# Filler products in TensorE's last waits, an earlier output product, and fused key words and counts in an audio tower

**Profile.** One profiled execution on the slowest core, in us unless ns is written; L12 is line 12 of the kernel. 1 busy time (PEld: TensorE's weight loads), 2 busy tenths in 40 slices (PEclk: granted clock), 3 DMA queues, 4 the chain that ended last, 5 costly groups with the idle time before them and its releaser, 6 DMA issues.

```text
span 3864.9 us, 61530 instructions
## 1 busy us (share of the span) xinstructions
PE 3114.9 (81%) x20324; PEld 1878.1 (49%) x20324; DVE 2672.6 (69%) x12887; ACT 1369.0 (35%) x3570; POOL 2730.6 (71%) x2852
## 2 busy tenths in 40 slices
PE   7377888888888888888788888888888888887844
PEld 4134445454545545464554536455454645545533
DVE  4767757786877768686776768677676867767322
ACT  2123234333424333343434334343433434343413
POOL 0177677777777777777777777777777777777770
PEclk9689889898999989999998999989999989998855
DMA  3023233232323323242332324232232423223320
GB/s 87 13 60 102 69 82 95 61 111 60 109 70 91 88 69 104 61 118 61 93 85 74 105 54 119 60 95 84 75 104 54 118 60 97 74 74 97 107 54 9
DMA packets 139974, 309.16 MB, mean 80 GB/s; under 512 B 54700, under 2 KB 56748, under 8 KB 139270
## 3 DMA queue, kind: packets, MB, share of 16 engines
q0 software_dynamic: 91136, 186.83, 18.5%
q1 hardware_dynamic: 48518, 118.40, 9.9%
HBM read 304.04 MB, written 0.99 MB: 79 GB/s over the span
## 4 chain that ended last, share of the span: by engine, by line
POOL 60%; issue 20%; PE 9%; DVE 9%; ACT 2%; DMA 0%; SPq 0%; POOLq 0%; DVEq 0%; ACTq 0%
POOL rowbuf L1203 60%; PE psum L435 2%; DVE lw L637 1%; DVE kvn L643 1%; PE psum L1230 1%; DVE cr L896 0%; PE psum L1536 0%; DVE lw L839 0%; DVE i L835 0%; DVE qT L1269 0%; PE psum L1162 0%; DVE i L849 0%; DVE kT L1269 0%; PE psum L482 0%; PE psum L1507 0%
## 5 line engine op out<-in xcount | busy, mean ns | idle before, releaser
L1203 POOL DMA_INDIRECT rowbuf<-table,idxT x2848 | 2730.4, 959 | 1050.1 <-issue 866.4
L435 PE MATMUL psum<-half_sb 128*128 128x484 f16 x2494 | 672.5, 391 | 33.4 <-ACT pr L1033 25.0
L1526 PE MATMUL psum<-ranks,half_sb 128*128 128x512 f16 x512 | 204.4, 399 | 239.1 <-DVE qT L1269 117.0
L435 PEld LDWEIGHTS psum<-half_sb 128*128 128x128 f16 x2494 | 227.0, 102 | 318.0 <-issue 123.9
L1269 DVE SCALAR_TENSOR_TENSOR qT<-psum,actT 128x512 f32<-128x512 f32 x256 | 174.3, 681 | 196.0 <-ACT actT L1045 195.7
L1536 PE MATMUL psum<-qT,ring 128*128 128x242 f32 x1024 | 266.6, 385 | 0.0
L1536 PE MATMUL psum<-kT,ring 128*128 128x242 f32 x1024 | 262.0, 379 | 0.0
L1526 PEld LDWEIGHTS psum<-ranks,half_sb 128*128 128x128 f16 x512 | 49.5, 97 | 422.4 <-DVE qT L1269 241.2
L1045 ACT ACTIVATE sm<-psum 128x512 f32<-128x512 f32 x256 | 153.5, 600 | 265.1 <-PE psum L1522 265.1
L1230 PE MATMUL psum<-rowbuf,wmain 128*32 128x128 f32 x4608 | 187.6, 313 | 57.7 <-DMA rowbuf<-table,idxT 57.7
L1521 PE MATMUL psum<-score_hi,half_sb 128*128 128x512 f16 x512 | 201.2, 393 | 30.4 <-ACT actT L1045 29.8
(11 more groups left out here) (388 smaller groups left out, 6387.8 us busy)
## 6 DMA issues: line engine op xcount, KB each, us to landing
ring<-blocks SPq DMA_DIRECT2D x256, 384.0 KB
rowbuf<-table,idxT POOLq DMA_INDIRECT x2848
xwin<-x SPq DMA_DIRECT2D x32, 272.2 KB
xT_sb<-xT SPq DMA_DIRECT2D x32, 62.5 KB
const_sb<-const SPq DMA_DIRECT2D x1, 1227.0 KB
half_sb<-half SPq DMA_DIRECT2D x1, 1182.0 KB, 23.3
rowbuf<-lattice SPq DMA_DIRECT2D x1, 1024.0 KB, 15.7
out<-h SPq DMA_DIRECT2D x16, 60.5 KB
```

What stands on the lines that cost most here:

```text
L435: nc.tensor.matmul(ps[bank][:, 0:DENSE * T], half_of("sel"), half_of("sel", 0, DENSE * T), start=True, stop=True)
L1203: pool.indirect_dma_start(rowbuf[:, n % SLOTS, i], None, table, bass.IndirectOffsetOnAxis(ap=idxT[b % 2][:, at:at + 1], axis=0))\
L1526: nc.tensor.matmul(ps[5][:, 0:COLS], half_of("sel", 128 * j), ranks[:], start=True, stop=True)\
```

**Timings so far.**

- median of 3 runs: 3876.56 us (3870.14 to 3880.91)
- profiled execution, its own time: 3866.71 us
- its span: 3864.9 us
- mean granted TensorE clock: 0.897
- busy share of the span: TensorE 81%, VectorE 69%, ScalarE 35%, GpSimd 71%
- 3600 to 3650 us: TensorE busy, clock: 47.89 us of 50, 0.92
- 3700 to 3750 us: TensorE busy, clock: 15.05 us of 50, 0.50
- 3777.5 to 3864.9 us: TensorE, VectorE, ScalarE busy, clock: 43.35, 20.33, 26.19 us of 87.4; 0.50
- GpSimd's waits for indices: 167.4 us before its first gather, 15.7 us in two more places
- all matmuls of the line of the older fillers and of the rest that it shares (128x484, f16): 2,494, mean 391 ns

**Reference program.**

```python
# product keys: per token and head the 16 best of 16 x 16 sums, then a causal attention over the picked rows
scores, idx = jax.lax.top_k(sim, PK_TOPK)                      # 16 per half key
index = (idx0[..., :, None] + idx1[..., None, :]).reshape(...)
score = (scores[0][..., :, None] + scores[1][..., None, :]).reshape(...)
final_scores, pk_idx = jax.lax.top_k(score, FINAL_TOPK)
final_indices = jnp.take_along_axis(index, pk_idx, axis=-1)
k = jnp.einsum('bnhk,bnhkd->bnhd', softmax(final_scores), keys_table[ind])     # gathered rows
v = jnp.einsum('bnhk,bnhkd->bnhd', softmax(final_scores), values_table[ind])
attn = jax.nn.softmax(where(causal, einsum('bihd,bjhd->bhij', q, k), neg))
out = einsum('bhij,bjhd->bihd', attn, v).reshape(b, n, HEADS * DIM) @ Wo
...
# linear attention, two layer norms and a feed-forward (h = relu([x, msg] @ W1) @ W2), then:
weights = x @ wr + br                                          # capacity layer
_, idx = jax.lax.top_k(weights, k); sel_idx = idx[:, :k - 1]
y = (gelu(sel @ w1 + b1) @ w2 + b2) * w_sel
return x.at[sel_idx].add(y)
```

**Change tried.** In the turns behind the last sequence's front (17 and 18), TensorE now does `late_tensor(n)` ahead of its waits: n products of 484 columns whose result nobody reads, into a bank that the dense path used before. There are 3, 13 and 3 in each pair of heads, 18 ahead of each sum step (3 ahead of the last with rows), and those of the table `LATE` in the back slots; a wait ahead of turns 17 and 18 frees the bank. The output product of the heads, sixteen small matmuls behind the last pair, is split by pair: in the last turn of the heads the parts of the first three pairs are done while a later pair waits for its norm. VectorE packs the words of the second top-16 with the bit fields the other way round, in one operation fewer per tile, and the two sums of the capacity layer's counts are taken by the operation ahead of them (`accum_out`) in place of a reduction of their own.

```diff
+LATE = {1: 6, 2: 1, 4: 6, 6: 3, 7: 1, 9: 8, 11: 1, 14: 16, 15: 1, 16: 3}
...
-        self.back, self.of, self.warm = k >= 3, k - 3, 1 <= k < B
+        self.back, self.of, self.warm, self.late = k >= 3, k - 3, 1 <= k < B, k > B
...
+        def late_tensor(pe, seen, n):
+
+            for _ in range(n if seen.late else 0):
+                nc.tensor.matmul(ps[4][:, 0:2 * T], half_of("sel"), half_of("sel", 0, 2 * T), start=True, stop=True)
...
-            nc.vector.tensor_scalar(kbits[:, 1], bits, 127, 15, ALU.bitwise_and, ALU.logical_shift_left)\
-                .then_inc(s_dve, seen.one())
             own = ci[:, 0:GATHERED]
-            nc.vector.tensor_tensor(own, own, low, ALU.bitwise_or).then_inc(s_dve, seen.one())
+            nc.vector.scalar_tensor_tensor(own, own, 7, low, ALU.logical_shift_left, ALU.bitwise_or).then_inc(s_dve, seen.one())
...
-            nc.vector.tensor_tensor(kbits[:, 1], kbits[:, 1], own, ALU.bitwise_or).then_inc(s_dve, seen.one())
+            nc.vector.scalar_tensor_tensor(kbits[:, 1], bits, 127, own, ALU.bitwise_and, ALU.bitwise_or).then_inc(s_dve, seen.one())
...
                 if u < UNITS:
+                    late_tensor(pe, seen, 18 if u < UNITS - 1 else 3)
                     pe.wait_ge(fetched[(b * UNITS + u) % SLOTS], landed(b * UNITS + u))
...
-            nc.vector.tensor_tensor(b_sm[:, 1], b_sm[:, 0], own, ALU.mult).then_inc(s_dve, seen.one())
-            dve.wait_ge(s_dve, seen.steps)
-            nc.vector.tensor_reduce(cnt[:, t:t + 1], b_sm[:, 1], AX.X, ALU.add).then_inc(s_dve, seen.one())
+            nc.vector.scalar_tensor_tensor(b_sm[:, 1], b_sm[:, 0], 1.0, own, ALU.mult, ALU.mult, accum_out=cnt[:, t:t + 1])\
+                .then_inc(s_dve, seen.one())
...
-            nc.vector.scalar_tensor_tensor(b_sm[:, 1], b_sm[:, 0], cnt[:, t:t + 1], b_sm[:, 1], ALU.is_gt, ALU.add)\
-                .then_inc(s_dve, seen.one())
-            dve.wait_ge(s_dve, seen.steps)
-            nc.vector.tensor_reduce(cnt[:, 2 + t:3 + t], b_sm[:, 1], AX.X, ALU.add).then_inc(s_dve, seen.one())
+            nc.vector.scalar_tensor_tensor(b_sm[:, 1], b_sm[:, 0], cnt[:, t:t + 1], b_sm[:, 1], ALU.is_gt, ALU.add,
+                                           accum_out=cnt[:, 2 + t:3 + t]).then_inc(s_dve, seen.one())
...
                 if seen.heads:
+                    late_tensor(pe, seen, 3)
                     pe.wait_ge(s_m_copied, seen(s_m_copied))
...
                 if seen.heads:
+                    if n and seen.late:
+                        joined_tensor(n - 1)
+                    late_tensor(pe, seen, 13)
                     pe.wait_ge(s_m_norm, seen(s_m_norm))
...
                 if seen.heads:
+                    late_tensor(pe, seen, 3)
                     pe.wait_ge(s_m_pTc, seen(s_m_pTc))
...
-                for t in range(2):
-                    for p in range(H2 // 2):
-                        last = nc.tensor.matmul(ps[5][0:P, C * t:C * t + C], outT[:, p, tile(t)],
-                                                V("l2f_o")[:, C * p:C * p + C], start=p == 0, stop=p == H2 // 2 - 1)
+                for n in range(3 if seen.late else 0, 4):
+                    last = joined_tensor(n)
                 last.then_inc(s_m_out, 1)
+
+        def joined_tensor(n):
+
+            for t in range(2):
+                last = nc.tensor.matmul(ps[5][0:P, C * t:C * t + C], outT[:, PAIRS[n], tile(t)],
+                                        V("l2f_o")[:, C * PAIRS[n]:C * PAIRS[n] + C], start=n == 0 and t == 0, stop=n == 3,
+                                        skip_group_check=True)
+            return last
...
         def back_tensor(pe, seen, slot):
             if not seen.back or slot is None:
                 return
+            late_tensor(pe, seen, LATE.get(slot, 0))
...
                         placed_tensor(pe, seen)
+                        if k > B:
+                            pe.wait_ge(s_d_kept, B)
```

More of the change, by code:

```diff
@@ L101, in __init__ @@
         self.heads, self.dense, self.back, self.of, self.items, self.points = False, False, False, 0, 0, 0
-        self.warm = False
+        self.warm, self.late = False, False
     def __call__(self, sem, n=1):
@@ L941, in pick_vector @@
             upper, lower = best[:, 0].bitcast(u32), best[:, 1].bitcast(u32)
-            nc.vector.tensor_scalar(idxF[:].rearrange("p (h k) -> p h k", h=GATHERED), lower, ROWS_BITS - 1, None, ALU.bitwise_and)\
+            nc.vector.tensor_scalar(idxF[:].rearrange("p (h k) -> p h k", h=GATHERED), lower, 7, ROWS_BITS - 1,
+                                    ALU.logical_shift_right, ALU.bitwise_and)\
                 .then_inc(s_dve, seen.one())
-            nc.vector.tensor_scalar(sbits[:], lower, 15, 127, ALU.logical_shift_right, ALU.bitwise_and)\
+            nc.vector.tensor_scalar(sbits[:], lower, 127, None, ALU.bitwise_and)\
                 .then_inc(s_dve, seen.one())
@@ L1925 @@
         "own": tiles((i == j) * 1.0), "high_key": np.broadcast_to(np.tile(place, GATHERED).view(np.float32), (P, GATHERED * n_cand)),
-        "low_key": np.broadcast_to(np.bitwise_or.outer(np.arange(GATHERED, dtype=np.uint32) * NKV, place).reshape(-1).view(np.float32),
+        "low_key": np.broadcast_to(np.bitwise_or.outer(np.arange(GATHERED, dtype=np.uint32) * NKV << 7, place).reshape(-1).view(np.float32),
                                    (P, GATHERED * n_cand)), "cos": cos, "sin": sin,
```

**Estimate beforehand.** GpSimd's gathers were taken to bound almost the whole kernel, leaving the 87.4 us drain. Clock 14 us, with counts 1.8, output product 2.6 and first indices, made 19; less 2 and 1.5, net 15 to 16: 3861 us, range 3852 to 3872.

**Outcome.** The edit hardly moved the run time (-0.32%).

The changed kernel took 3863.64 us (median of 21 runs, 3851.52 to 3872.81) against 3873.02 us for the kernel before, run beside it (21 runs, 3866.83 to 3884.93). The ratio is 0.9968 with a 95% interval of 0.9959 to 0.9978: 12.4 us faster, between 8.5 and 15.9. The profiled execution has a span of 3861.8 us.

A forecast was written before the change was run, and what follows sets the result against it.

The forecast's parts named there:

- What counts is the drain: Behind the last gather, 3777.5 to 3864.9: this 87.4 us chain decides the gain, as GpSimd's gathers bound almost everything before.
- The clock gives 14 us, less 3.5 for a late rise and overruns: Drain: a lifted clock shrinks 37 us of TensorE work by 14 us; 2 us off for the clock, 1.5 for overruns.
- A filler takes 0.2 us and thirteen fit the wait for the norm: Pairs of heads: thirteen 484-column fillers plus moved products need about 3.2 us of the 4.5 us wait at full clock.
- The output product gives 2.6 us: End of the heads: three quarters of the output product's 3.53 us leave the end, saving 2.6 us.
- The fused counts give 1.8 us: Capacity layer's counts near the end: four reductions of 0.42 us each go, 1.8 us with their gaps.
- If the clock stayed down, each pair would overrun by 2.3 us: Drain, adverse case: clock stays 0.50, three pairs overrun about 2.3 us each, the last stage 3.5 us; 3882 us.
- The drain's gain is the kernel's gain: Whole kernel: nearly all the net 15 to 16 us comes from the drain; the first indices give under 1 us.
- 3861 us: Whole kernel: forecast time, range 3852 to 3872; chances 0.70 faster, 0.27 within 0.3%, 0.03 slower.

**Why the prediction was right in its mechanism and in its time, and where its terms were off.**

**The main cause.** The kernel became faster because the unread products keep TensorE's clock up behind the last gather. In that drain, the time from the start of the last gather's transfer to the end, the granted clock had been 0.50 from end to end; with the change it is 0.69 and 0.80 in the first two stretches of ten microseconds, 1.00 in the next four and 0.76 in the one behind them. A 121x242 product with the values went from 638 to 393 ns. The drain went from 87.4 to 71.7 us. With the fillers left out and all else kept, the clock was 0.50 again and the drain 84.2 us, so by one profile of each 12.5 of the 15.7 us are the fillers', which is what the unread products are called here. That kernel was not measurably faster than the one before (ratio 0.9999, 0.9988 to 1.001). With the fillers alone, the output product and the counts as before, the drain was 10.3 us shorter and the ratio 0.9965 (0.9950 to 0.9979), as good as the whole change's 0.9968 (0.9959 to 0.9978).

**"What counts is the drain": held on average, not from one execution to the next.** The prediction took the whole gain from the 87 us behind the last gather, as GpSimd issues gathers back to back before it. In the pair of profiles the time ahead of the drain was not fixed: the last gather's transfer started 12.6 us later with the change. GpSimd waited 189.4 us for indices and not 183.1, and the 2,848 gathers took 2736.4 us and not 2730.4. Both amounts scatter without the change's doing: a second profile of the changed kernel has waits of 173.7 us and gathers of 2741.9 us, and the kernel before with only the new key words has gathers of 2740.3 us.

**"The clock gives 14 us, less 3.5 for a late rise and overruns": right in kind, too cautious.** Net 10.5 us was forecast for the fillers and 12.5 measured. The two parts were both larger than forecast. Over the chain's pieces TensorE's own products add up to about 42 us without the fillers and 27.5 with them, so the clock gave some 14.5 us, where 12 were left after the late rise. And nine fillers stood in the chain for 3.9 us, where 1.5 had been taken off for overruns. The slow start is there: the clock was down to half when the second pair began, two groups of three fillers stood in the chain for 1.21 and 1.32 us, and the stage from the last transfer to that pair's scores became 0.9 us longer (10.5 to 11.4). The pairs behind it ran at the full clock and took 10.0 us in place of 13.0.

**"A filler takes 0.2 us and thirteen fit the wait for the norm": held.** In each pair of heads thirteen fillers stand in TensorE's wait for the normalised rows. Fillers started 0.20 us apart at the full clock, and TensorE was idle for 1.1 to 1.4 us behind them in each pair. The Trainium skill, TensorE: Matmul & The Clock Gate, Part 1, gives for back-to-back products of 512 columns 426.7 ns from start to start at the low clock and 215.7 ns at the high one; in the trace of before they are 0.43 and 0.21 to 0.22 us apart, so it agrees.

**"The output product gives 2.6 us": held.** Three quarters of the product moved into earlier waits. The part left in the chain was 1.09 us where it had been 3.53, in the kernel without the fillers, which makes 2.4 us, and 0.65 us at the full clock.

**"The fused counts give 1.8 us": this term was too large as a saving.** Four reductions on VectorE near the very end went into the operations ahead of them. The counting itself did become 1.7 us shorter (4.71 to 2.98 us). But it had ended hardly later than the other branch, TensorE's last product. In the kernel without the fillers VectorE then waited 0.79 us for that product, and the end came only 0.9 us earlier. The prediction read the longer of two parallel branches as if it were the only one. The fused form also is not free: the readout of the accumulator is an instruction of its own, 0.08 us. The Trainium skill, VectorE: DVE Perf Modes, section "Two Vector instructions with no wait between them", says that an operation which writes out its accumulator is two instructions; the trace shows both.

**"If the clock stayed down, each pair would overrun by 2.3 us": overstated, as far as a run shows it.** The clock never stayed down with the fillers in, so the case itself was not seen. The nearest is one pair of the kernel that leaves out the fillers ahead of the sums, whose wait lay mostly at the low clock: from its scores to the transposes behind the norm it took 7.2 us, against 6.7 before, where the prediction's figures, 3.2 us at the full clock and so twice that at the low one in a wait of 4.5 us, give 1.9 us more. The clock rose before the thirteen were through.

**"The drain's gain is the kernel's gain": true only on the average.** The drain gave 15.7 us, the whole kernel 12.4 (8.5 to 15.9). In a second comparison of the same kernels it was 15.1 us (ratio 0.9961, 0.9948 to 0.9974). Between them lies what the prediction left out of its reasoning: the time up to the drain scatters. The indices of the second sequence, for which GpSimd has to wait, came at 398.8 us in one execution and 413.5 us in another of the same program; in the first TensorE's clock from 280 to 340 us was 0.97, in the other 0.77. A suspicion that the new key words caused the late ones, which five profiles in a row seemed to bear out, did not stand: the change with the old words was at 0.9959 and with the new ones at 0.9961. Whether the 3 us between 12.4 and 15.7 are this scatter alone stays open; both intervals contain 15.

**"3861 us": the two errors in it partly cancel.** The forecast was 15.5 us below 3876.56 us, the median of three runs. In the comparison the kernel before took 3873.02 us, 3.5 less, and the gain was 12.4 us by the ratio and 9.4 by the medians. That 3863.64 us lies only 2.6 us from the forecast is in part luck.

**What to carry to other kernels.**

Where a kernel ends in a chain of short products and waits at the low clock, the waits can be filled with unread products, sized for about two thirds of each wait at the full clock: here, of 109, nine stood in the chain, for 3.9 us, and the drain was 12.5 us shorter than without them. In a second profile of the same program 14 stood in the chain, for 5.3 us, eight of them at the low clock in one wait of the last stage, and the drain was 70.6 us in place of 71.7. Before booking a shorter branch as a gain, look when the branch beside it ends. And a cause that shows in five single profiles may still be chance: here one execution more of the same program broke the pattern, and a timed comparison of the suspect alone showed no cost.

**What the runs showed of the hardware that was not expected.**

The same program's clock follows different paths in different executions: in the second turn (280 to 340 us) it was 0.74, 0.81 and 0.77 in one and 1.00, 0.91 and 1.00 in another, at much the same busy time of TensorE (50.6 and 48.8 us of 60). Of the 14.7 us between the two arrivals of the second sequence's indices 3.4 were there at the first sequence's (168.8 and 165.4 us); the other 11.3 arose in that turn. The Trainium skill, TensorE: Matmul & The Clock Gate, Part 1, says that the number of slow matmuls at a kernel's start varies from run to run of the same kernel, with 6, 11 or 14 of them. The difference here lies at 280 to 340 us, far behind the start, and no run here shows what set it off.

In the drain the clock also fell with fillers present: to 0.54 for ten microseconds in the last stage of the kernel with the fillers alone, and to 0.52 in a pair of the kernel without those ahead of the sums. In the second profile of the whole change it was 0.83 for ten microseconds of the last stage. TensorE had been busy for 8.0 and 8.3 us of the ten microseconds ahead of the stretches with 0.54 and 0.52. Fillers that are sized for the full clock make a high clock likely, not certain.
